# Ten row scatters of the last early dispatch, moved from between two gathers to behind the last one

## The edit

The ten scatters of dispatch 3 were issued behind the gathers of group 77 (58 + 12 + 7). They are now issued behind the gathers of the last group (97) and behind the adds that follow it, ahead of the loop of the fifth dispatch. The number of instructions and what they move stay the same.

```diff
@@ -73,8 +73,6 @@
 def sent_group(d):
     r = DISPATCH[d][1]
-    if r is None:
-        return EARLY + BLK * 6 + SL - 1
     return KG + RB * (r + 3) + (5 if d == LAST_D - 1 else SL + 1)
@@ -533,7 +531,7 @@
-                for d in range(EARLY_D):
+                for d in range(LAST_D):
                     if q == sent_group(d):
                         scatter(d)
@@ -546,6 +544,8 @@
             for n in range((NG - EARLY - LEAD) // BLK, STEPS - 1):
                 add(n)
+
+            scatter(LAST_D)
 
             cnt = pool.alloc_register("pool_count")
```

More of the change, by code:

```diff
@@ L89, in build @@
     assert NT == LG * LG and NT % 2 and NG % BLK == 0 and EARLY % BLK == 0 and STEPS % VT == 0
-    assert VISITS % 2 == 0 and NG % RK == 0 and SL % BLK == 0 and sent_group(LAST_D) < NG
+    assert VISITS % 2 == 0 and NG % RK == 0 and SL % BLK == 0
     ctx = ExitStack()
```

## The program it belongs to

```python
xn = _layernorm(x)
x = x + gnn(xn, weight, src, dst, edge_type_8, edge_weight) + mix(xn, ...)
x = x + ffn(_layernorm(x), Wg, bg, W1, b1, W2, b2)

# gnn: per relation r a segment sum over its edges, then a block-diagonal product
msg = h[edge_src] * edge_norm[:, None]
agg = jax.ops.segment_sum(msg, edge_rel * N + edge_dst, num_segments=R * N)
out = jnp.einsum('rnbi,rbio->nbo', agg, W)

# ffn: the two best experts of each row
top_w, top_i = jax.lax.top_k(xf @ Wg + bg, 2)
out = sum(w_dense[:, e:e+1] * (gelu(xf @ W1[e] + b1[e]) @ W2[e] + b2[e]) for e in range(8))
```

## The kernel as it stood

| | before |
|---|---|
| time, median of 3 | 1020.17 us |
| the profiled execution, its own time | 1022.15 us |
| its span | 1020.4 us |
| TensorE busy | 836.7 us (82%) |
| GpSimd (POOL) busy | 556.8 us (55%) |
| VectorE busy | 507.6 us (50%) |
| ScalarE busy | 323.1 us (32%) |
| gathers, `ys<-rel_messages,idx` | 392, 962 ns each |
| row scatters, `expert_rows<-dispatch,sloti` | 40, 1002 ns each |
| adds of the steps, `out<-scratch,toki` (line 522) | 20, 1616 ns each |
| share of POOL in the chain that ended last | 15% |

### Profiler output for the unedited kernel

How to read it: one execution, slowest core, us unless ns; L and a number is a source line. 1 busy time by engine, 2 the same in 40 slices (tenths; PEclk the granted TensorE clock), 3 DMA queues, 4 the chain that set the end, 5 groups by cost and what they waited for, 6 DMA issues and landing times.

```text
span 1020.4 us, 19439 instructions
## 1 busy us (share of the span) xinstructions
PE 836.7 (82%) x4834; PEld 720.7 (71%) x4835; DVE 507.6 (50%) x1798; ACT 323.1 (32%) x744; POOL 556.8 (55%) x586
## 2 busy tenths in 40 slices
PE   4887899778676876759999799898269999999995
PEld 2444677667465665648888688787269899899994
DVE  4674345687888777765455344444212322222221
ACT  2443222244432534213222122122023333333431
POOL 4452777777777676577777777773221211121211
PEclk9999999998997898789999999999579999999997
DMA  8877633333434243274666566666224352524221
GB/s 293 356 324 287 212 115 104 107 105 101 131 103 129 88 129 94 84 270 139 193 192 213 177 189 206 181 203 212 76 62 114 72 162 45 191 36 119 36 37 21
DMA packets 57491, 150.75 MB, mean 148 GB/s; under 512 B 11495, under 2 KB 34535, under 8 KB 49416
## 3 DMA queue, kind: packets, MB, share of 16 engines
q0 software_dynamic: 29120, 65.45, 24.9%
q1 hardware_dynamic: 22336, 44.64, 12.3%
q10 hardware_dynamic: 5960, 39.80, 10.3%
HBM read 105.70 MB, written 44.15 MB: 147 GB/s over the span
## 4 chain that ended last, share of the span: by engine, by line
PE 42%; DVE 17%; POOL 15%; issue 12%; DMA 5%; DVEq 5%; ACT 1%; ACTq 1%; SPq 1%; POOLq 0%
PE banks L1076 13%; PE banks L1068 12%; POOL ys L532 11%; PE banks L869 6%; PE banks L827 4%; DMA out<-scratch,toki 3%; DVE oh L1289 2%; PE banks L894 2%; POOL expert_rows L512 2%; DVE scratch L1383 2%; DVE scratch L1357 2%; POOL out L522 1%; DVEq L1275 1%; DMA ln2b<-in_vecs 1%; PE banks L817 1%
## 5 line engine op out<-in xcount | busy, mean ns | idle before, releaser
L532 POOL DMA_INDIRECT ys<-rel_messages,idx x392 | 376.9, 962 | 139.7 <-issue 129.4
L750 ACT ACTIVATE ys<-banks,eb1T 128x128 f32<-128x128 f32 x432 | 155.4, 367 | 362.7 <-PE banks L1068 338.2
L869 PE MATMUL banks<-ys,oh 128*128 128x256 f32 x784 | 205.6, 409 | 52.8 <-DVE oh L1289 52.8
L869 PEld LDWEIGHTS banks<-ys,oh 128*128 128x128 f32 x784 | 152.7, 204 | 86.2 <-issue 66.7
L580 POOL DMA_INDIRECT out<-scratch,toki x34 | 52.6, 1548 | 211.8 <-DVEq L1748 205.4
L1289 DVE TENSOR_SCALAR oh<-iota,dstf,ew 128x128 f32 x392 | 110.6, 359 | 38.3 <-issue 11.6
L1068 PE MATMUL banks<-ys,xnT 128*128 128x128 f32 x896 | 111.9, 284 | 7.7 <-ACT ys L750 6.4
L1068 PEld LDWEIGHTS banks<-ys,xnT 128*128 128x128 f32 x896 | 109.0, 199 | 10.8 <-ACT ys L750 7.7
L1068 PE MATMUL banks<-ys,xn 128*128 128x128 f32 x832 | 100.0, 277 | 6.5 <-ACT ys L750 6.5
L1068 PEld LDWEIGHTS banks<-ys,xn 128*128 128x128 f32 x832 | 96.9, 192 | 8.9 <-ACT ys L750 8.0
L1076 PE MATMUL banks<-xnT,ys 128*128 128x256 f32 x448 | 101.3, 379 | 0.0
(11 more groups left out here) (218 smaller groups left out, 930.9 us busy)
## 6 DMA issues: line engine op xcount, KB each, us to landing
rel_messages<-ys SPq DMA_DIRECT2D x24, 1024.0 KB, 4.5
xnT<-in_ew ACTq DMA_DIRECT2D x18, 1024.0 KB, 6.7
xn<-in_ew ACTq DMA_DIRECT2D x18, 1024.0 KB
ys<-expert_rows SPq DMA_DIRECT2D x56, 132.0 KB, 2.6
ys<-rel_messages,idx POOLq DMA_INDIRECT x392
out<-acc SPq DMA_DIRECT2D x5, 640.0 KB, 3.6
acc<-in_x SPq DMA_DIRECT2D x1, 1280.0 KB, 14.8
expert_rows<-padrows SPq DMA_DIRECT2D x9, 132.0 KB, 1.7
```

Of the source, the lines that this page charges most:

```text
L532: pool.indirect_dma_start(out=ring[:, q % SL, j, :], out_offset=None, in_=y_dram[:, :], in_offset=bass.IndirectOffsetOnAxis(ap=idx[:, c:c ...
L750: act.activation(h[:, m, :], up_banks[m % UB][:, m // UB * P:m // UB * P + P], ACT.Gelu, bias=eb1T[:, bass.ds(e, 1), m:m + 1].rearrange("p ...
L869: mm = pe.matmul(banks[:, bass.ds(p % 2, 1), 0:C], oh[:, k % 2, j, :], ring[:, slot, j, :] if isinstance(slot, int) else ring[:, bass.ds(s ...
```

## Forecast, written ahead of the run

The prediction took GpSimd to set the pace, with the scatters still ahead of the fifth dispatch's deviation: 1020.2 - 4.1 (idle gap filled) + 0.5 (lower TensorE clock) = 1016.6 us, range 1013.8 to 1019.8 us, 8 times in 10.

## Measured

The edit hardly moved the run time (-0.49%).

The kernel takes 1015.85 us (median of 6 runs, 1013.91 to 1017.02); before, in the same comparison, it took 1020.02 us (6 runs, 1019.28 to 1023.22). The ratio is 0.9951, with a 95% interval of 0.9934 to 0.9969: faster by about 0.5%.

A forecast was written before the change was run, and what follows sets the result against it.

The forecast's parts named there:

- GpSimd sets the pace where the scatters stood: From 560 to 694 us GpSimd issues gathers and adds with gaps of 0.30 us only, and TensorE follows it.
- two stalls (5.8 and 4.0 us): TensorE's waits behind late adds, 5.8 us behind the ten scatters and 4.0 us at 641 us, were to vanish.
- the slow products behind them: Products of TensorE after each stall run slowly, eight in 3.4 us instead of 1.9 us; 1.5 and 1.7 us saved.
- lost in the same way: At 641 us TensorE loses 4.0 us more, as at the first stall, where the add behind the scatters is late.
- The scatters end at about 705.2 us: Behind the last add, at about 690.6 us, GpSimd issues the ten scatters until about 705.2 us, and only then the deviation.
- the filled gap: GpSimd's 4.38 us of idle time ahead of the fifth dispatch's deviation is filled by scatters; net gain about 4.1 us.
- the ordinary gap of issue: One usual gap of 0.3 us between GpSimd instructions, charged against the idle time filled ahead of the deviation.
- The way to the other side: Final waits for landing adds (3.68 and 2.85 us) double, ending at about 1022.6 us; slower by over 0.2%: 0.07.
- 0.5 us for a lower clock of TensorE ahead of the router: TensorE, idle some 10 us longer ahead of the router, may meet it at a lower clock; 0.5 us charged.

## Looking back

### Why the prediction was right

It forecast 1016.6 us (1013.8 to 1019.8), faster at 0.75; 1015.85 us was measured.

The main cause: ten scatters, 12.8 us of issuing on GpSimd, left the place where every gather and add behind them was late, and went to a place on the same engine where 4.38 us had been idle. The instruction that opens the router of the fifth dispatch, the inverse deviation, moved from 709.39 to 704.06 us, 5.3 us, and the span shrank by 6.2 us; by the medians the gain is 4.2 us (the profiled execution before was 2.1 us slower than its median, the one after was not). The rest of the 12.8 us was given back because GpSimd issues in order and the scatters stood ahead of that instruction, whose input, the variance from VectorE, was ready 8.4 us earlier. With the deviation put ahead of the same ten scatters, the kernel took 1006.8 us, 9.1 us less than the changed one.

Point by point:

- GpSimd sets the pace where the scatters stood, and TensorE follows it: right for the kernel before. VectorE's waits for landed adds fell from 32.6 to 2.4 us between 500 and 712 us. With the scatters gone, TensorE no longer waited for GpSimd there. With the scatters put singly among the last ten groups' gathers, TensorE stalled again by 5.5 and 5.9 us, and the kernel took 1022.0 us.
- TensorE gives up its two stalls (5.8 and 4.0 us) and the slow products behind them, 13.0 us together, and ends the edges near 695 us: right; it ended at 693.9 us instead of 707.8 us, 13.9 us earlier. But the second stall was not quite "lost in the same way" as the first, as the prediction has it: the add ahead of the first landed within 4 us, the one ahead of the second took 8.3 us. Landings of 8.7 and 8.2 us also stood ahead of later stalls, of 5.9 us with the scatters spread over the last ten groups and of 3.9 us with five of them put back. So the lateness of GpSimd and a long landing made the second stall together, and no run separates their shares.
- The scatters end at about 705.2 us, with the deviation behind them: right, 704.06 us. The gain expected from the filled gap, 4.1 us, was 1.2 us too small against the traces (against the medians it fits, 4.2 us). Of the 1.2 us, 0.4 us were won ahead of the place that the change touches, 0.4 us are the shorter waits for the adds at the end, 0.1 us the gathers, 0.1 us the scatters themselves (12.4 us instead of 12.5 us), and 0.3 us the ordinary gap of issue, which was charged and did not occur ahead of the deviation.
- The way to the other side, that the last two waits for landing adds double among other transfers: they did not. They were 3.12 and 3.05 us, 6.17 us together, against 3.68 and 2.85 us before. Both waits are over before the first of the scatters is issued, so these meet nothing there.
- 0.5 us for a lower clock of TensorE ahead of the router: wrong, nothing was lost. The windows of all engines, busy time of PE, PEld, DVE, ACT and POOL, then the granted clock of TensorE, the DMA share and GB/s, before and then after:

```profile
695.00:707.00 12.00, 12.00 (x74) 10.97 (x73) 6.18 (x20) 2.94 (x8) 3.47 (x3) 1.00 0.35 50
707.00:720.00 13.00, 6.98 (x33) 5.56 (x31) 3.39 (x17) 3.56 (x8) 1.27 (x1) 0.74 0.58 213
```

```profile
695.00:707.00 12.00, 1.12 (x4) 0.60 (x4) 2.00 (x12) 1.70 (x5) 8.11 (x9) 0.59 0.85 305
707.00:720.00 13.00, 6.23 (x26) 5.34 (x26) 3.30 (x28) 2.23 (x7) 0.00 (x0) 0.50 0.01 2
```

The clock does fall earlier: with TensorE almost idle from 694 us on, it is 0.59 of 2.4 GHz on the mean between 695 and 707 us, where it was 1.00, and then 0.50, which is the lower level of 1.2 GHz. The four products that then come first (L953) took 1.12 us instead of 0.84 us, which vanished in the wait for ScalarE behind them (1.04 us instead of 1.31 us). From the start of the deviation to TensorE's first tile of the late experts (L1055) it took 38.7 us before and 38.3 us after. The later products of the router ran no slower: the twenty of the gate (L961) took 4.43 us both times, as the clock had been low there before, too. Of the 0.4 us won, 0.3 us lie ahead of ScalarE's first instruction behind the deviation: before, it followed VectorE's centering and copying of the rows, at 710.96 us; after, these had ended at 697.2 us, and it followed the deviation itself, at 705.30 us.

The Trainium skill, page "DMA: Bandwidth & Descriptors", section "SWDGE vs HWDGE vs iDMA", says that for DMAs issued from GpSimd a core of GpSimd itself computes the descriptors in software. The traces fit this: the ten scatters took GpSimd 12.5 us at their old place, 12.4 us behind the last gather and 12.5 us behind the deviation. This time moved the end of the kernel only where GpSimd reached something late because of it; behind the deviation it still idled for 6.7 us after the tenth.

### What to carry to other kernels

Moving work later on a saturated in-order engine pays only as much as idle time it fills at its new place, up to the next instruction there that someone waits for: read that gap in the timeline (here 4.4 us of 12.8 us) before counting the stalls that vanish elsewhere. Then look at what stands directly behind the new place; a 1.3 us instruction behind 12.4 us of scatters was worth another 9 us when it was put ahead of them. Spreading the same work among the gathers brought nothing (1022.0 us), because that engine had no idle time there: its gaps were 0.30 us each, and a step took it 12.0 us even without them, where TensorE needed 11.4 us.

### What the runs showed of the hardware

The landing of an accumulating indirect DMA (128 rows of 256 floats added to the output in memory) varied by more than a factor of two, with an issue time of always about 1.6 us. For the adds whose landing the trace of the kernel before has, it was 3.6 us at least, 3.8 us in the median and 8.3 us at most. The chain of waits shows it as one piece from issue to landing, first before, then after, then with the scatters among the last gathers:

```profile
633.63 8.30 DMA out<-scratch,toki
```

```profile
656.38 4.23 DMA out<-scratch,toki
```

```profile
676.97 8.71 DMA out<-scratch,toki
```

The long ones fell into stretches in which the 16 DMA engines were busy for 0.80 (633 to 642 us, before) and 0.91 (676 to 686 us) of the time, but the short one stands in a stretch of 0.90 (656 to 661 us). So the load alone does not explain it, and what does is left open. It matters because two result buffers leave little room: in each of the three traces with these scatters among the gathers (all ten or five behind group 77, or one behind each of the last ten groups), a landing of 8.2 to 8.7 us stood ahead of a stall of TensorE. The Trainium skill, page "DMA: Bandwidth & Descriptors", section "Anatomy of one DMA — SWDGE (gpsimd) path", puts a fixed cost of about 2.0 us on a DMA on this path, most of it the confirmation from the memory written to; a usual add (3.88 us from issue to landing, of which 1.58 us were issuing) took 2.3 us beyond its issue, which is near that; the longest took 7.1 us, which is not.
